# One rewrite of all five engines' programs in a four-layer attention and state kernel

**Trace summary.** How to read it: one execution, slowest core, us unless ns; L and a number is a source line. 1 busy time by engine, 2 the same in 40 slices (tenths; PEclk the granted TensorE clock), 3 DMA queues, 4 the chain that set the end, 5 groups by cost and what they waited for, 6 DMA issues and landing times.

```text
span 438.8 us, 6613 instructions; the slowest of 8 cores (419.4 to 438.8 us)
## 1 busy us (share of the span) xinstructions
PE 365.4 (83%) x2384; PEld 283.8 (65%) x2384; DVE 288.6 (66%) x600; ACT 203.4 (46%) x557; POOL 141.3 (32%) x142
## 2 busy tenths in 40 slices
PE   0699999968999877889878875688965998999994
PEld 0698777645687655566655732377844986887872
DVE  0798659594837986678543699875798338752632
ACT  0279998835667445775542200612415022731713
POOL 3016544620815537134205148000540005220500
PEclk9999999995999988989998966598865566788885
DMA  7998510000000000000010000001010000000001
GB/s 178 312 315 276 118 28 3 0 26 1 0 1 1 0 2 1 1 0 1 1 25 0 1 1 0 0 1 24 1 26 0 1 14 11 0 2 0 1 0 48
DMA packets 8751, 15.66 MB, mean 36 GB/s; under 512 B 3600, under 2 KB 7312, under 8 KB 8080
## 3 DMA queue, kind: packets, MB, share of 16 engines
q1 hardware_dynamic: 8720, 15.25, 12.3%
HBM read 13.67 MB, written 0.52 MB: 32 GB/s over the span
## 4 chain that ended last, share of the span: by engine, by line
PE 61%; DVE 24%; ACT 6%; issue 5%; DMA 2%; POOL 1%; SPq 0%; DVEq 0%; ACTq 0%
PE bank L627 7%; PE bank L701 7%; PE bank L709 7%; PE bank L644 6%; PE bank L660 5%; DVE av L1553 5%; PE bank L939 4%; PE bank L947 4%; PE bank L606 3%; PE bank L914 3%; DMA fold_w<-in_wts_dram 2%; PE bank L615 2%; PE bank L694 2%; ACT p L1046 2%; DVE av L1542 2%
## 5 line engine op out<-in xcount | busy, mean ns | idle before, releaser
L1235 POOL TENSOR_TENSOR p<-p,rs 128x512 f32<-128x512 f32 x64 | 65.8, 1051 | 95.6 <-DVE rs L1417 95.6
L1046 ACT ACTIVATE p<-bank,nm 128x256 f32<-128x256 f32 x128 | 59.6, 478 | 29.0 <-DVE nm L1410 27.8
L1410 DVE TENSOR_REDUCE nm<-bank 128x2 f32<-128x512 f32 x64 | 42.9, 686 | 26.8 <-PE bank L627 25.7
L627 PE MATMUL bank<-c_hi,q_parts 128*128 128x256 f32 x128 | 41.4, 344 | 7.1 <-DVE q_parts L1403 5.4
L644 PE MATMUL bank<-wts,p 128*128 128x128 f32 x256 | 39.8, 284 | 0.9 <-ACT pt L1061 0.8
L627 PEld LDWEIGHTS bank<-c_hi,q_parts 128*128 128x128 f32 x128 | 27.1, 212 | 15.1 <-issue 8.4
L660 PE MATMUL bank<-pt,v 128*64 128x256 f32 x256 | 34.5, 391 | 2.3 <-ACT pt L1061 2.3
L1249 POOL TENSOR_TENSOR rstd<-ve,nhalf 128x2 f32<-128x2 f32 x10 | 7.0, 701 | 90.7 <-DVE ve L1468 90.7
L627 PE MATMUL bank<-c_lo,q_parts 128*128 128x256 f32 x128 | 36.0, 303 | 0.0
L644 PEld LDWEIGHTS bank<-wts,p 128*128 128x128 f32 x256 | 29.6, 145 | 9.0 <-issue 6.2
L1021 ACT ACTIVATE q_parts<-bank,bq 128x256 fp32r<-128x256 f32 x64 | 25.4, 487 | 17.3 <-PE bank L606 17.3
(11 more groups left out here) (203 smaller groups left out, 786.8 us busy)
## 6 DMA issues: line engine op xcount, KB each, us to landing
wts<-in_wts_dram SPq DMA_DIRECT2D x4, 1856.0 KB, 23.4
x_d<-in_x_dram SPq DMA_DIRECT2D x4, 256.0 KB, 4.2
c_d<-in_ctx_dram SPq DMA_DIRECT2D x4, 256.0 KB, 6.6
wts<-in_wts_dram SPq DMA_DIRECT2D x1, 1024.0 KB, 12.4
kvrg<-kvrg SPq DMA_DIRECT2D x8, 128.0 KB, 2.3
fold_w<-in_wts_dram SPq DMA_DIRECT2D x1, 768.0 KB, 8.4
rows<-in_rows_dram SPq DMA_DIRECT2D x1, 640.0 KB, 11.6
x_t<-in_x_dram SPq DMA_DIRECT2D x4, 128.0 KB, 6.0
```

Source lines behind the costliest of these rows:

```text
L627: last = mm(bank[:, t * C:(t + 1) * C], q_parts[:, h, t * P:(t + 1) * P].bitcast(PART), c_part[:, n, :].bitcast(PART), start=c_part is c_h ...
L1046: last = A(p0[:, h % 4, qt, :], ring(g, RING_USE[g]["scores", n, h])[:, qt * C:(qt + 1) * C], ACT.Exp, bias=nm0[:, h % 4, qt:qt + 1], accu ...
L1235: GT(p0[:, h % 4], p0[:, h % 4], rs0[:, h].unsqueeze(2).to_broadcast([P, 2, C]), ALU.mult).then_inc(on(g, "l0_P"), 1)
L1410: V.tensor_reduce(nm0[:, h % 4, :], two(ring(g, RING_USE[g]["scores", n, h])[:]), AX, ALU.max, negate=True).then_inc(on(g, "l0_nm"), 1)
```

**Timings so far.**

| | us |
|---|---|
| three timed runs | 430.8, 432.11, 434.71 (median 432.11) |
| profiled execution, slowest core (its own time is this span) | 438.8 |
| spans of the eight cores in it | 419.4 to 438.8 |
| PE busy | 365.4 (83% of the span) |
| DVE busy | 288.6 (66%) |
| ACT busy | 203.4 (46%) |
| POOL busy | 141.3 (32%) |
| mean granted PE clock, slowest core | 0.852 of full speed |

**Computes.**

```python
x = L0(x, ctx)          # cross attention, 8 heads over 64 channels, keys = the sequence axis of 256
    xn = (x - mean) * rsqrt(var + EPS) * gamma + beta     # one mean and var per sample
    q = Wq @ xn + bq;  k, v = split(Wkv @ ctx + bkv)
    out = Wo @ (softmax(q k^T / 8) v) + bo;  x + out
x = L1(x, ctx)          # token mixing with a state per head
    xa = ln(x); sx = shift(xa) - xa
    w, k, v, r, g = five mixes of xa and sx, each through its projection
    for each of the 64 positions:                         # 32 heads, state 8 x 8
        a = k_l outer v_l
        out = r_l . (faaaa * a + s)
        s = a + w_l * s
    x = x + (groupnorm(outs) * silu(g)) @ Wo.T
    xc = ln(x); ...; x = x + sigmoid(xr2 @ fWr.T) * (relu(xk2 @ fWk.T)**2 @ fWv.T)
x = L2(x, ctx)          # self attention, cross attention, MLP; 16 heads of 16
    x = x + attention(ln(x), ln(x), mask_self) @ w_ao + b_ao
    x = x + attention(ln(x), ctx, mask_cross) @ w_co + b_co
    x = x + gelu(ln(x) @ w1 + b1) @ w2 + b2
x = L3(x, ctx)          # one head of 256
    x + alpha * (softmax((x w_q^T)(ctx w_k^T)^T / 16) (ctx w_v^T)) @ w_o^T
```

**Patch.** Every engine's program is written anew, in these parts:

- Layer 0 goes by pairs of samples, one on the upper 64 rows of a tile and one on the lower. Its matmuls take plain 32-bit floats, without the parts. A projection is one matmul over 64 rows for two heads, a score is one over 64 rows, and the two of a pair stand on different row halves of PE. The queries of one sample are copied by ACT, those of the other by DVE. The values of two samples are accumulated in the two halves of one result, which is added to x without a further matmul.
- The keys and values of the cross attention and of layer 3, which depend on the context alone, are computed in the scan phase. The value projection writes its two halves where the attention reads them, so that no DMA swaps them.
- The MLP's activation is one ACT instruction, in place of six steps on ACT, DVE and POOL. The bias rows of the residual are added on POOL. Softmax of layer 3 is divided after the product.
- In the scan phase POOL multiplies seven of eight pairs of states by r, and DVE the eighth.
- The order (`TURNS`) is a list of (stream, steps), with layer 0 split into streams of its own on each engine. Streams 4 and 5 of PE are the main parts of group 0 and of group 1. Loads are split and reordered.

```diff
+def l0_uses(pair):
+    n0, n1 = 2 * pair, 2 * pair + 1
+    return ([("q", pair, 0)] + [("s", n, j) for j in (0, 1) for n in (n0, n1)] + [("v", n0, 0), ("v", n1, 0)]
+            + [("q", pair, 1)] + [("s", n, j) for j in (2, 3) for n in (n0, n1)])
+USES = [u for pair in range(ALL) for u in l0_uses(pair)]
+G_USES = len(USES) // NG
...
+R_BY_POOL = [True] * 7 + [False]
...
-RUNS = dict(
-    sync=(
...
+TURNS = dict(
     tensor=(
...
+        (2, 1), (1, 1), (2, 1), (4, 1), (1, 1), (4, 1), (2, 1), (4, 2), (3, 1), (4, 1), (2, 1), (4, 1), (2, 1), (4, 1), (2, 1), (4, 2), (1, 2),
+        (2, 1), (4, 1), (1, 1), (4, 2), (1, 2), (2, 1), (3, 1), (4, 1), (2, 1), (3, 1), (2, 1), (4, 1), (1, 1), (3, 1), (4, 1), (2, 1), (4, 1),
+        (1, 1), (4, 3), (3, 1), (4, 1), (2, 2), (3, 2), (4, 1), (2, 1), (4, 4), (2, 1), (4, 1), (2, 1), (3, 2), (4, 3), (5, 1), (4, 1), (5, 1),
...
-            def swap(g, a):
-                sp.wait_ge(*at(g, "v_sb", a + 1))
-                sp.wait_ge(*at(g, "v_bd", a))
-                sp.dma_start(vsw[g][0:L], vsb[g][L:P]).then_inc(v_swap[g], 16)
-                sp.dma_start(vsw[g][L:P], vsb[g][0:L]).then_inc(v_swap[g], 16)
...
+            def l0_scores():
+                for u, (what, n, j) in enumerate(USES):
+                    banks_free(u)
...
+                        if u == 0:
+                            pe.wait_ge(fold_a, 1)
+                        pe.wait_ge(l0_xn, n // PAIRS + 1)
+                        for i in range(2):
+                            for b2 in range(2):
+                                r = slice(D0 * b2, D0 * b2 + D0)
+                                last = mm(banks[b2][:, i * C:(i + 1) * C], qk[r, (2 * j + i) * P:(2 * j + i + 1) * P], xn[r, n, :], start=True, stop=True)
+                    elif what == "s":
+                        pe.wait_ge(*((l0_qa, l0_qv)[n % 2], queries_of(n // 2, j)))
+                        pe.wait_ge(ld_ctx[n // G], 64)
+                        for qt in range(2):
+                            for e in range(2):
+                                last = mm(banks[e][:, qt * C:(qt + 1) * C], q0[D0 * e:D0 * e + D0, n % 2, j, qt * P:(qt + 1) * P], ctx_rows(n, e),
+                                          start=True, stop=True)
+                    else:
+                        if n == 0:
+                            pe.wait_ge(fold_a, 2)
+                        for kt in range(2):
+                            last = mm(banks[kt], ctx_rows(n, kt)[:, kt * P:(kt + 1) * P], uv[D0 * kt:D0 * kt + D0, :], start=True, stop=True)
...
+            def l0_values():
+                for pair in range(ALL):
+                    for h in range(H0):
+                        if h == 0:
+                            pe.wait_ge(l0_va, 2 * pair + 2)
...
+                        at_head = [HEADS.index((2 * pair + b2, h)) for b2 in range(2)]
+                        for i in at_head:
+                            pe.wait_ge(*turned(i))
+                        for kt in range(2):
+                            for b2 in range(2):
+                                last = mm(yp[D0 * b2:D0 * b2 + D0, 0:C], v0[:, b2, kt, h * D0:(h + 1) * D0], pt0[:, at_head[b2] % 8, kt, :],
+                                          start=h == 0 and kt == 0, stop=h == H0 - 1 and kt == 1)
+                        last.then_inc(l0_AV, 1)
+                        yield
...
+            def values_by_parity(g, to, wname, src, name):
+                for b in range(G):
+                    for t in range(CT):
+                        for e in range(2):
+                            last = mm(to[L * e:L * e + L, b * P:(b + 1) * P], src[:, t, b * L:(b + 1) * L], w(wname, t)[:, e * P:(e + 1) * P],
+                                      start=t == 0, stop=t == CT - 1)
+                last.then_inc(on(g, name), 1)
...
-            def l0_project(g, n, part):
-                banks = [ring_use(g, RING_USE[g]["project", n, part] + i) for i in range(2)]
...
-                        pe.wait_ge(*at(g, "l0_xn", 1))
-                        pe.wait_ge(fold, 2)
-                    for i in range(2):
-                        for j in range(2):
-                            for x_part in (x_hi, x_lo):
...
-            def l0_scores(g, n, h):
-                if h % 2 == 0:
-                    pe.wait_ge(*at_ring(g, RING_USE[g]["project", n, h // 4] + h % 4 // 2))
-                    pe.wait_ge(*at(g, "l0_split", 1))
-                bank = ring_use(g, RING_USE[g]["scores", n, h])
-                for t in range(2):
-                    for c_part in (c_hi, c_lo):
-                        last = mm(bank[:, t * C:(t + 1) * C], q_parts[:, h, t * P:(t + 1) * P].bitcast(PART), c_part[:, n, :].bitcast(PART),
...
-            def l0_output(g, n):
-                r = slice(L * (n % 2), L * (n % 2) + L)
-                pe.wait_ge(*at(g, "l0_y", n + 1))
-                pe.wait_ge(*at(g, "l0_x1", n // 2))
...
-                yield from spread(0)
-                for k in range(1, 8):
-                    yield from spread(k)
+                for k in range(8):
+                    spread(k)
+                    yield
+                    if k == 1:
+                        pe.wait_ge(ld_w[2], 16)
+                        pe.wait_ge(*at(g, "bonus", 1))
+                        channel_major(g, R[g][0], "ca_k", ctxT[g], "ctx_p")
+                        yield
+                    elif k == 3:
+                        pe.wait_ge(*at(g, "ctx_k", 1))
+                        values_by_parity(g, R[g][0], "ca_v", ctxT[g], "ctx_p")
+                        yield
+                    elif k == 5:
+                        pe.wait_ge(fold_a, 4)
+                        pe.wait_ge(*at(g, "ctx_x", 1))
+                        channel_major(g, R[g][0], "x_k", ctxT[g], "ctx_p")
...
-            def l0_q(g, n, part):
-                for i in range(2):
-                    act.wait_ge(*at(g, "l0_proj", 6 * n + 2 * part + i + 1))
-                    act.wait_ge(*at(g, "l0_S", 8 * n - 4 + 4 * part))
-                    for j in range(2):
-                        h = 4 * part + 2 * i + j
-                        last = A(q_parts[:, h].bitcast(PART), ring(g, RING_USE[g]["project", n, part] + i)[:, j * C:(j + 1) * C], ACT.Identity, bias=bq8[:, h:h + 1])
...
+            def l0_copies():
+                for u, (what, n, j) in enumerate(USES):
+                    if what == "q":
+                        act.wait_ge(l0_use, u + 1)
+                        if u == 0:
+                            act.wait_ge(fold_v, 1)
+                        for i in range(2):
+                            last = A(q0[:, 0, 2 * j + i, :], use_banks(u)[0][:, i * C:(i + 1) * C], ACT.Identity, bias=bq8[:, 2 * j + i:2 * j + i + 1])
+                        last.then_inc(l0_qa, 1)
+                        yield
+                    elif what == "v":
...
-                    if c >= 1:
-                        yield
-                        act.wait_ge(*at(g, "utu", c))
-                        A(tb[g][:, 2 * c - 2:2 * c, :], tb[g][:, 2 * c - 2:2 * c, :], ACT.Tanh, scale=0.7978845608028654).then_inc(on(g, "uth"), 1)
+                yield from norm_out(g, 5, by_sample(hT[g]), "ml_s", "ml_b")
+                for c in range(4):
+                    act.wait_ge(*at(g, "h1_p", c + 1))
+                    for i in range(2):
+                        j = 2 * c + i
+                        last = A(tb[g][:, j, :], R[g][c][:, i * TOK:(i + 1) * TOK], ACT.Gelu_apprx_tanh, bias=col("b1", j))
+                    last.then_inc(on(g, "ug"), 1)
+                    yield
...
+                    if R_BY_POOL[k]:
+                        pool.wait_ge(*at(g, "wkv_s", k + 1))
+                        a2 = av[g][:, k // 4, 2 * (k % 4):2 * (k % 4) + 2].rearrange("p s b l -> p s (b l)")
+                        GT(a2, a2, rT[g][:, k // 4:k // 4 + 1, :].to_broadcast([P, 2, TOK]), ALU.mult).then_inc(on(g, "wkv_p"), 1)
...
-                    yield
-                    pool.wait_ge(*at(g, "ut", c + 1))
-                    s = slice(2 * c, 2 * c + 2)
-                    GT(tb[g][:, s, :], tb[g][:, s, :], ub[g][:, s, :], ALU.mult).then_inc(on(g, "utu"), 1)
...
-                    dve.wait_ge(*at(g, "l0_proj", 0))
-                V.tensor_copy(c_hi[:].bitcast(PART), c_raw[g][:]).then_inc(vec_l0_step, 1)
-                dve.wait_ge(vec_l0_step, l0_steps.next())
-                V.tensor_tensor(c_lo[:].bitcast(PART), c_raw[g][:], c_hi[:], ALU.subtract).then_inc(on(g, "l0_split"), 1)
-            def l0_q_low(g, n, part):
-                for i in range(2):
-                    u = RING_USE[g]["project", n, part] + i
-                    dve.wait_ge(*at(g, "l0_qhi", 4 * n + 2 * part + i + 1))
-                    for j in range(2):
-                        h = 4 * part + 2 * i + j
-                        last = V.scalar_tensor_tensor(q_parts[L:P, h].bitcast(PART), ring(g, u)[L:P, j * C:(j + 1) * C], bq8[L:P, h:h + 1], q_parts[L:P, h], ALU.add, ALU.subtract)
...
```

(181 more changed lines are left out.)

1340 lines of the change are left out of this document (576 added, 764 removed), and 34 rows, old and new, of tables (WTS, scalar, tensor, vector).

**Estimate beforehand.** PE was taken to bound layer 0, and a chain through all engines the two groups' main parts. Savings of 28 us less 6 us for the order gave 432 - 22 = 410 us, range 384 to 438 us.

**After the run.** Change in run time: +5.3%.

The change made the kernel slower: 453.92 us median of four runs (452.59 to 455.45) beside 432.12 us (430.8 to 434.71), a ratio of 1.053 (95% interval 1.048 to 1.058). The profiled execution has a span of 453.5 us on its slowest core, beside 438.8 us before; that execution of the kernel before was 6.7 us longer than its median, so the profiles differ by 14.7 us where the medians differ by 21.8 us. Some runs are a few per cent longer, with the cores of one half of the chip at a lower clock: the experiments give the median of the other, undisturbed runs, and all ratios and differences are taken from these.

The account below looks back on a forecast made before the run.

Parts of the forecast that it names:

- 28 us of savings by the rewritten operations: Whole kernel: 8 us layer 0 samples, 3 us start, 4 us MLP, 8 us context and swap, some 5 us DVE lists.
- the 6 us for the order: Main parts: group 1 runs alone after group 0, with uncovered waits and long low-clock matmuls; 6 us taken back.
- strongest way to the other side: Last part alone leaves PE idle, half clock, over 170 us; stage before can't pack tighter: about 445 us; no own chance.
- the 4 us for the MLP's activation: MLP's chain: one-instruction activation removes two DVE and POOL steps, one of them 1074 ns; 4 us saved.
- the 8 us for the context's keys and values and the swap: Context keys and values made in the scan phase, and no swap by DMA: 8 us saved.
- The scores in two row halves: Layer 0: four plain matmuls on row halves take 1.01 us for two heads, against 0.93 us; scores gain nothing.
- 8 us were forecast over eight samples: Layer 0: projections halve, DVE loses remainders, ACT loses copies; estimated 1 us less for each of eight samples.
- 3 us at the start: Start of the kernel: nothing is split any more, so 3 us saved.
- The low clock of the last part: Group 1's main part alone: at a low clock its matmuls are long, as 9.95 us of attention values show.

**Why the prediction was wrong.**

The forecast was 410 us, with 384 to 438 us as its range, and 453.92 us were measured. Its sum had 28 us of savings by the rewritten operations and 6 us given back by the order.

**The step that failed is the 6 us for the order.** It was read rightly that the main part of group 0 would be nearly done before that of group 1 begins, which then runs alone. Its price was guessed and not worked out, though the forecast named the size that it could have as its strongest way to the other side: a last part alone of over 170 us, and 445 us for the whole. The last part was 179.6 us, and began at 273.9 us where the kernel before began it at 219.6 us. With a semaphore for each group for 26 signals and an order that lets both main parts overlap, the same operations took 403.94 us in place of 453.92 us. So the order together with the shared counters cost 50 us where 6 us were forecast, and this is the main cause of the slower kernel: 432 us before, 28 us less by the rest of the rewrite, and 50 us more by these two.

**Why the order is as it is was missed altogether.** The rewrite lets both groups count in one semaphore for each signal. Group 1 can't start its first norm before group 0 has signalled its last. With only the order changed, to one that has layer 0 of group 1 first, that layer was done at 202.9 us, but the norm waited until 284.55 us, and the kernel took 480.8 us. With only the semaphores changed it took 454.37 us. Both had to change together. The forecast's way to the other side had as its condition that the stage before the last can't be packed tighter. It could: with the new operations and the new order that stage, layer 0 of group 1, took 104 us in place of 174 us, with shared counters as with separate ones. Under shared counters this was worth nothing, as the main part of group 1 still had to wait. The two lines of the full diff that make the counters shared, in the helper that gives each wait its count, were passed over in the forecast.

**The savings by the operations were there, and by one measure larger than said.** 28 us were forecast. Against the kernel before, in the order that it had, the new operations with their own counters and the new order took 28 us less (403.94 beside 432.12 us). But all new orders here were laid by one rule (layer 0 as early as it can go, then the main part of group 1, then that of group 0), and for the old operations that rule is worse than the order they had: under it they took 451.0 us. With both under the rule the difference is 47 us with a semaphore for each group (451.0 and 403.94 us), and 47 us with shared counters too (527.6 and 480.8 us, though PE's clock was lower in the first of them from the start). Told in this way the whole is 432 us, 18 us more by the rule's order, 47 us less by the new operations, and 50 us more by the shared counters and the order under them. So the term of the savings was right or under-sized by some 20 us, as one counts, and the term of the order was under-sized by 44 us, or by 62 us where the 18 us are counted to it. The 47 us also hold what the rule gains from laying layer 0 in several streams. That was not tried by itself, nor were the single terms of the 28 us, such as the 4 us for the MLP's activation and the 8 us for the context's keys and values and the swap.

**The scores in two row halves gained nothing in the chain of waits, but cost PE less time in all.** The forecast was that they gain nothing. Where they bound the kernel, two heads took 0.93 us at the least as eight matmuls with parts; 1.01 us were forecast for four plain ones, and 1.06 to 1.16 us were measured. But PE was busy with the scores of all 64 heads for 48.2 us before and for 41.0 us after, at mean granted clocks of 0.85 and 0.87, and for 45.1 and 38.3 us in the two kernels with a semaphore for each group whose order was laid by the rule. So some 7 us of PE's time may belong to the saving; what they are worth in the span no run shows. That the halves work side by side shows in PE's busy time: 128 matmuls of 445 ns on the one half and 128 on the other are each busy for the same 40.8 us, and for 41.0 us together. The Trainium skill says the same in "TensorEngine Tiling (Array Packing)", section "Key Properties": different tiles can run their weight loads and matmuls in parallel. The trace agrees.

**Layer 0 of group 0 did not get quicker.** 8 us were forecast over eight samples, and 3 us at the start. The first projection does start 5.7 us earlier, at 16.1 us in place of 21.8 us. But the last x of group 0 is begun at 99.90 us in place of 93.94 us. From 20 us to there PE was busy for 73.1 of 79.5 us and did the scores of 36 heads (four of them of group 1 already); before, from 24 to 94 us, it was busy for 68.5 of 70 us with 32 heads. That is 2.2 us a head both times. Each head costs PE a little less (2.03 us in place of 2.14 us, with all that PE does beside it), and PE idles for the difference. Part of the earlier start is lost again, since PE works at half the pace until about 32 us (the last point below): four pieces of the chain, the first projection and the scores of three pairs of heads, took 2.08, 2.03, 2.01 and 2.01 us, and from 38 to 50 us such pieces took 0.98 to 1.06 us, so 4 us went there. In the kernel before it was some 2 us (3.78 us for sixteen projections and 1.71 us for the scores of two heads, in place of 2.3 and 0.94 us). The saving came later: layer 0 of group 1, beside the main part of group 0, took 104 us with the new operations and 139 us with the old ones when the same rule laid both orders. Which operation gives how much of that was not taken apart.

**The eighth pair of states, multiplied on DVE in place of POOL, moved nothing that can be seen.** DVE takes 0.69 us for its product, from 324.80 us, as soon as its last scan ends, and POOL ends the product of the seventh pair at 324.22 us. POOL would need about 1.3 us, by its mean of 1291 ns. That is an estimate of 0.6 us for each group where the group is alone; no run tried all eight on POOL.

**The low clock of the last part was told rightly and does not tell the kernels apart.** PE's granted clock is 0.75 in the last stage, after as before. It is 0.77 in the last stage of the kernel that took 403.94 us, so hardly any of that one's gain can rest on it.

**What to carry to other kernels.**

When two streams of work are to overlap, read which semaphore each wait counts in before reading any duration: a counter that both share is an order between them, whatever the schedule says, and a schedule found under it will look reasonable. A stage that a change leaves alone at the end is priced as a chain, instruction by instruction, and set against what it overlapped with before; busy shares alone do not give it. To judge operations, compare kernels whose order is laid by the same rule: here the new operations gave 47 us in that way, and the shared counters with the order under them cost 50 us. And say what order the old kernel had: the one it came with was worth 18 us over the rule's.

**What the runs showed beside that.**

- The chain of waits puts 19% of the span of the changed kernel, 87 us, under "issue", as if the engine had waited for nothing. 57 us of that are four pieces in the stage where group 1 runs alone, and they are a misreading. This is the first of them, between two instructions of POOL:

```profile
342.03 0.70 POOL rstd L1081
342.73 16.16 issue
358.93 0.69 POOL rstd L1081
```

The timeline of the same 16 us shows DVE, PE and ACT at work one after another, and gives POOL's second instruction as waiting 16.19 us for DVE. Where a chain reports issue time of many microseconds, the timeline decides.

- PE's first scores in the changed kernel, at 20.3 us, took 2.03 us for two heads, and those from 44 us on 1.06 us. The pace doubles near 32 us: four transposes took 1.04 us at 29.2 us, and eight took 1.16 us at 32.2 us. The profile's column gives the granted clock as 1.00 in both stretches, but the trace of this core holds no record of the clock before 32.5 us, so the 1.00 ahead of that is no reading. A clock at half speed until then would fit; it is not shown.
